# Gate and up projections of two token tiles by one level of Strassen's scheme, in an fp32 mixture-of-experts kernel

### What is the reference?

```python
# x: (64, 64, 256); Wg, Wu: (8, 256, 1024); Wd: (8, 1024, 256); Sg, Su, Sd: the same without the first axis
g = jnp.einsum('bsd,edf->ebsf', h, Wg)
u = jnp.einsum('bsd,edf->ebsf', h, Wu)
expert_outs = jnp.einsum('ebsf,efd->ebsd', jax.nn.silu(g) * u, Wd)
expert_output = jnp.einsum('be,ebsd->bsd', gating_probs, expert_outs)
shared = jnp.einsum('bsf,fd->bsd', jax.nn.silu(h @ Sg) * (h @ Su), Sd)
return x + (1.0 - sg) * expert_output + sg * shared      # sg: one number per sequence
```

### What was edited?

Two token tiles are handled together. With the weight blocks A11, A12 (gate, for the two halves of the model width) and A21, A22 (up), and the token blocks B11, B21 (first tile) and B12, B22 (second tile), the four sums gate and up of both tiles are a 2x2 by 2x2 block product. It is made of seven block products instead of eight, from sums S1 to S4 of weight blocks and T1 to T4 of token blocks. VectorE makes these sums, and they are split into high part and remainder like the rest. Where two results need one product, ScalarE copies its PSUM bank to another bank, and the next products are accumulated on top of that copy (`start=False`); one product (P7) is copied to SBUF, and VectorE adds it to the up sums. The four banks of `gu_ps` have one buffer each, and the four down sums take the other four banks. A unit is now one slice of two tiles; there are 288.

The down products are issued two units late. Seven token operands of a pair take more room than SBUF has for all pairs: two pairs are kept, and split tokens and the accumulated output go to DRAM and come back for each expert (3.67 MB and 1 MB for a pair). The next expert's weights are summed and split in three successive units for each slice, written to DRAM, and loaded into their place when the old slice is done. VectorE and ScalarE do the splitting that GpSimd did, and all loops are unrolled.

The diff, cut to its core:

```diff
+S1, S2, S3, S4, A11, A12, A22, D1, D2, A21 = range(10)
+NOPER = 9
+NRAW = 6
+B11, T3, T1, B21, T2, B22, T4 = range(7)
+NX = 7
...
+        gu_ps = ctx.enter_context(nc.psum_tensor("gu_ps", [P, 4, TB], F32))
+        down_ps = ctx.enter_context(nc.psum_tensor("down_ps", [P, 2, K, TB], F32))
+        x_scratch = nc.dram_tensor("x_scratch", [NP, P, NX * 2 * TB], F32, kind="Internal").ap()
+        w_scratch = nc.dram_tensor("w_scratch", [NF, 2, P, NOPER * P], F32, kind="Internal").ap()
+        acc_scratch = nc.dram_tensor("acc_scratch", [NP, P, 2 * K * TB], F32, kind="Internal").ap()
...
+            e, s = divmod(k, NF)
+            first = (e - 1) * NP * NF + NF + 3 * s
+            return first, first + 1, first + 2
+        prepared = {}
+        for k in range(NF, NE * NF):
+            for what, n in zip(("sum", "hi", "lo"), prep_units(k)):
+                prepared[what, n] = k
...
+            def load_slot(k):
+                e, s = divmod(k, NF)
+                n = (e * NP - 1) * NF + s
+                sp.wait_ge(p_done[3], n + 1)
+                sp.wait_ge(d_done[0], n + 1)
+                sp.wait_ge(d_done[1], n + 1)
+                sp.wait_ge(split_hi_stored, 16 * (k - NF + 1))
+                sp.dma_start(w_hi[:, s].bitcast(F32), w_scratch[s, 0]).then_inc(slot_landed[s], 16)
+                sp.wait_ge(split_lo_stored, 16 * (k - NF + 1))
+                sp.dma_start(w_lo[:, s].bitcast(F32), w_scratch[s, 1]).then_inc(slot_landed[s], 16)
...
+            def product(bank, a, b, n, first):
+                s, x = n % NF, n // NF % 2
+                out = gu_ps[:, bank, :]
+                c = slice(a * P, (a + 1) * P)
+                nc.tensor.matmul(out, w_hi[:, s, c], xop[:, x, b, 0], start=first, stop=False, skip_group_check=True)
+                nc.tensor.matmul(out, w_lo[:, s, c], xop[:, x, b, 0], start=False, stop=False, skip_group_check=True)
+                return nc.tensor.matmul(out, w_hi[:, s, c], xop[:, x, b, 1], start=False, stop=True,
+                                        skip_group_check=True)
...
+            for n in range(NU + LAG):
+                m = n - LAG
+                g, f = divmod(n, NF)
+                e = g // NP
+                if n < NU:
+                    if e == 0 and g == 0:
+                        pe.wait_ge(wlo_pool, f + 1)
+                    elif g % NP == 0:
+                        pe.wait_ge(slot_landed[f], 32 * e)
+                    if f == 0 and g >= NP:
+                        pe.wait_ge(x_landed[g % 2], 16 * ((g - NP) // 2 + 1))
+                    token_wait(n, B11)
+                    if n > 0:
+                        pe.wait_ge(s1_done, n)
+                    product(BX, A11, B11, n, True).then_inc(p_done[1], 1)
+                if m >= 0:
+                    down_wait(0, m)
+                    down(0, 0, m)
+                if n < NU:
+                    if g == 0:
+                        pe.wait_ge(wlo_dve, f + 1)
+                    token_wait(n, T3)
+                    if n > 0:
+                        pe.wait_ge(p7_copied, n)
+                    product(BV, S3, T3, n, True).then_inc(p_done[7], 1)
+                    token_wait(n, T2)
+                    pe.wait_ge(p1_copied, n + 1)
+                    product(BY, S2, T2, n, False).then_inc(p_done[6], 1)
+                if m >= 0:
+                    down(0, 1, m).then_inc(d_done[0], 1)
+                if n < NU:
+                    token_wait(n, B21)
+                    product(BX, A12, B21, n, False).then_inc(p_done[2], 1)
+                    token_wait(n, T1)
+                    pe.wait_ge(u_copied, n + 1)
+                    product(BY, S1, T1, n, False).then_inc(p_done[5], 1)
+                    token_wait(n, T4)
+                    product(BZ, A22, T4, n, False).then_inc(p_done[4], 1)
+                if m >= 0:
+                    down_wait(1, m)
+                    down(1, 0, m)
+                    down(1, 1, m).then_inc(d_done[1], 1)
+                if n < NU:
+                    token_wait(n, B22)
+                    pe.wait_ge(u2_done, n + 1)
+                    product(BY, S4, B22, n, False).then_inc(p_done[3], 1)
 
...
+            for n in range(NU + 1):
+                m = n - 1
+                g, f = divmod(n, NF)
+                if n < NU:
+                    act.wait_ge(p_done[1], n + 1)
+                    if n > 0:
+                        act.wait_ge(s2_done, n)
+                    nc.scalar.copy(gu_ps[:, BY, :], gu_ps[:, BX, :]).then_inc(p1_copied, 1)
+                    act.wait_ge(p_done[6], n + 1)
+                    if n > 0:
+                        act.wait_ge(u1_done, n)
+                    nc.scalar.copy(gu_ps[:, BZ, :], gu_ps[:, BY, :]).then_inc(u_copied, 1)
+                    act.wait_ge(p_done[7], n + 1)
+                    nc.scalar.copy(p7_sb[:], gu_ps[:, BV, :]).then_inc(p7_copied, 1)
+                if m >= 0:
+                    round_h(0, m)
+                    round_h(1, m)
+                if n < NU:
+                    act.wait_ge(p_done[2], n + 1)
+                    if n >= 2:
+                        act.wait_ge(hlo_done[0], n - 1)
+                    nc.scalar.activation(h1[:, n % 2], gu_ps[:, BX, :], ACT.Silu).then_inc(s1_done, 1)
+                    if n + 2 < NF:
+                        hi_raws(n + 2)
+                        hi_sums(n + 2)
+                    if ("hi", n) in prepared:
+                        hi_raws(prepared["hi", n])
+                        hi_sums(prepared["hi", n])
+                    act.wait_ge(p_done[3], n + 1)
+                    if n >= 2:
+                        act.wait_ge(hlo_done[1], n - 1)
+                    nc.scalar.activation(h2[:, n % 2], gu_ps[:, BY, :], ACT.Silu).then_inc(s2_done, 1)
+                    if g + 1 < NP and f >= 4:
+                        tokens(g + 1, f - 4)
...
+            def weight_sums(k):
+                def blk(b):
+                    return stage[:, k % 2, b * P:(b + 1) * P]
+                dve.wait_ge(raw_landed[k % 2], 16 * (k // 2 + 1))
+                nc.vector.tensor_tensor(blk(S1), blk(A21), blk(A22), ALU.add).then_inc(s_done, 1)
+                minus(blk(S3), blk(A11), blk(A21), s_done)
+                dve.wait_ge(s_done, 4 * k + 1)
+                minus(blk(S2), blk(S1), blk(A11), s_done)
+                dve.wait_ge(s_done, 4 * k + 3)
+                minus(blk(S4), blk(A12), blk(S2), s_done)
...
+            for n in range(NU + LAG + 2):
+                g, f = divmod(n, NF)
+                last_of = n % NF == NF - 1
+                if n >= 3 and (n - 3) % NF == NF - 1:
+                    scale(1, n - 3)
+                if n + 2 < NF:
+                    weight_sums(n + 2)
+                if ("sum", n) in prepared:
+                    weight_sums(prepared["sum", n])
+                if n < NU:
+                    dve.wait_ge(p_done[5], n + 1)
+                    dve.wait_ge(p7_copied, n + 1)
+                    if n >= 2:
+                        dve.wait_ge(h_done[1], n - 1)
+                    nc.vector.tensor_tensor(u2[:, n % 2], p7_sb[:], gu_ps[:, BY, :], ALU.add).then_inc(u2_done, 1)
+                if n >= 2 and (n - 2) % NF == NF - 1:
+                    scale(0, n - 2)
+                if 1 <= n <= NU:
+                    rest_h(0, n - 1)
+                if n < NU:
+                    dve.wait_ge(p_done[4], n + 1)
+                    if n > 0:
+                        dve.wait_ge(h_done[0], n)
+                    nc.vector.tensor_tensor(u1[:], p7_sb[:], gu_ps[:, BZ, :], ALU.add).then_inc(u1_done, 1)
+                if 1 <= n <= NU:
+                    rest_h(1, n - 1)
+                if n < NU:
+                    dve.wait_ge(s1_done, n + 1)
+                    dve.wait_ge(u1_done, n + 1)
+                    nc.vector.tensor_tensor(h1[:, n % 2], u1[:], h1[:, n % 2], ALU.mult).then_inc(h_done[0], 1)
+                    dve.wait_ge(s2_done, n + 1)
+                    nc.vector.tensor_tensor(h2[:, n % 2], u2[:, n % 2], h2[:, n % 2], ALU.mult).then_inc(h_done[1], 1)
+                if n >= 2 and (n - 2) % NF == NF - 1:
+                    accumulate(0, n - 2)
+                if n >= 3 and (n - 3) % NF == NF - 1:
+                    accumulate(1, n - 3)
+                if n + 2 < NF:
+                    lo_sums(n + 2)
+                if ("lo", n) in prepared:
+                    lo_sums(prepared["lo", n])
+                    lo_raws(prepared["lo", n])
+                if n == 1:
+                    coefficients()
+                if g + 1 < NP and f >= 4:
+                    tokens(g + 1, f - 4)
...
-    w = np.concatenate([columns(wg, sg), columns(wu, su), down], axis=3)
+    w = np.concatenate([gate, up[:, :, :, 1:], down, up[:, :, :, :1]], axis=3)
```

More of the change, by code:

```diff
@@ L36 @@
 WARM = 9
-def not_first(b):
-    return not (isinstance(b, int) and b == 0)
+BX, BY, BZ, BV = range(4)
+S1, S2, S3, S4, A11, A12, A22, D1, D2, A21 = range(10)
[3 more added lines that the diff above has]
```

(289 more changed lines are left out.)

242 lines of the change are left out of this document (76 added, 166 removed).

### What does the profiler show before the change?

One profiled execution on the slowest core, in us unless ns is written; L12 is line 12 of the kernel. 1 busy time (PEld: TensorE's weight loads), 2 busy tenths in 40 slices (PEclk: granted clock), 3 DMA queues, 4 the chain that ended last, 5 costly groups with the idle time before them and its releaser, 6 DMA issues.

```text
span 2370.3 us, 29688 instructions
## 1 busy us (share of the span) xinstructions
PE 2359.4 (100%) x10383; PEld 1951.0 (82%) x10383; DVE 996.1 (42%) x1322; ACT 706.4 (30%) x1159; POOL 288.2 (12%) x153
## 2 busy tenths in 40 slices
PE   8999999999999999999999999999999999999999
PEld 6888888888888888888888888888888888888887
DVE  7334444344443444443444434444434444344443
ACT  2222222222323232223222222222222323232222
POOL 6000500031000500050001300050003200050000
PEclk9999999999999999999999999999999999999999
DMA  4000100000000100010000100010000000000000
GB/s 182 0 0 0 53 0 0 0 28 25 0 0 0 53 0 0 0 46 7 0 0 7 46 0 0 0 53 0 0 0 27 27 0 0 0 0 18 18 18 18
DMA packets 13398, 37.07 MB, mean 16 GB/s; under 512 B 1616, under 2 KB 1744, under 8 KB 13392
## 3 DMA queue, kind: packets, MB, share of 16 engines
q1 hardware_dynamic: 13104, 36.48, 4.7%
q10 hardware_dynamic: 288, 0.52, 0.1%
HBM read 32.80 MB, written 4.19 MB: 16 GB/s over the span
## 4 chain that ended last, share of the span: by engine, by line
PE 98%; DVE 1%; DMA 0%; issue 0%; ACT 0%; SPq 0%; DVEq 0%; ACTq 0%
PE g_ps L195 11%; PE g_ps L196 11%; PE g_ps L197 11%; PE down_ps L195 11%; PE u_ps L196 11%; PE u_ps L197 11%; PE u_ps L195 11%; PE down_ps L197 11%; PE down_ps L196 11%; DVE w_lo L353 0%; DVE h_lo L336 0%; DMA w_stage<-w 0%; DVE h L333 0%; ACT h_hi L293 0%; DVE coef L370 0%
## 5 line engine op out<-in xcount | busy, mean ns | idle before, releaser
L333 DVE TENSOR_TENSOR h<-u_ps,h 128x512 f32<-128x512 f32 x575 | 397.2, 691 | 954.3 <-PE u_ps L197 954.3
L293 ACT CAST h_hi<-h 128x512 fp32r<-128x512 f32 x575 | 357.2, 621 | 893.8 <-DVE h L333 893.8
L336 DVE TENSOR_TENSOR h_lo<-h,h_hi 128x512 fp32r<-128x512 f32 x575 | 413.8, 720 | 395.0 <-ACT h_hi L293 395.0
L289 ACT ACTIVATE h<-g_ps 128x512 f32<-128x512 f32 x575 | 344.0, 598 | 756.4 <-PE g_ps L197 756.4
L195 PE MATMUL down_ps<-h_hi,w_hi 128*128 128x512 f32 x1154 | 449.2, 389 | 4.3 <-DVE scaled L345 3.3
L197 PE MATMUL down_ps<-h_hi,w_lo 128*128 128x512 f32 x1154 | 448.9, 389 | 0.0
L195 PE MATMUL g_ps<-x_hi,w_hi 128*128 (+1 forms) x1150 | 448.4, 390 | 0.4 <-DVE w_lo L353 0.2
L196 PE MATMUL down_ps<-h_lo,w_hi 128*128 128x512 f32 x1154 | 448.7, 389 | 0.0
L196 PE MATMUL g_ps<-x_lo,w_hi 128*128 (+1 forms) x1150 | 447.8, 389 | 0.0
L197 PE MATMUL g_ps<-x_hi,w_lo 128*128 (+1 forms) x1150 | 447.6, 389 | 0.0
L195 PE MATMUL u_ps<-x_hi,w_hi 128*128 (+1 forms) x1150 | 447.4, 389 | 0.0
(11 more groups left out here) (43 smaller groups left out, 601.2 us busy)
## 6 DMA issues: line engine op xcount, KB each, us to landing
w_stage<-w SPq DMA_DIRECT2D x71, 384.0 KB, 3.0
out_acc<-x_t SPq DMA_DIRECT2D x7, 512.0 KB, 12.7
out<-out_acc SPq DMA_DIRECT2D x7, 512.0 KB, 2.6
out<-out_acc SPq DMA_DIRECT2D x2, 256.0 KB, 2.1
out_acc<-x_t ACTq DMA_DIRECT2D x1, 256.0 KB, 3.3
w_stage<-w ACTq DMA_DIRECT2D x1, 256.0 KB, 4.2
out_acc<-x_t SPq DMA_DIRECT2D x1, 256.0 KB, 4.0
gates<-gating SPq DMA_DIRECT2D x1, 256.0 KB, 8.2
```

What stands on the lines that cost most here:

```text
L289: nc.scalar.activation(h[:, s % 2, :], g_ps[:, s % 2, :], ACT.Silu).then_inc(silu_done, 1)
L293: nc.scalar.copy(h_hi[:, s % 2, :], h[:, s % 2, :]).then_inc(h_hi_done, 1)
L333: nc.vector.tensor_tensor(h[:, s % 2, :], u_ps[:, s % 2, :], h[:, s % 2, :], ALU.mult).then_inc(h_done, 1)
L336: nc.vector.tensor_tensor(h_lo[:, s % 2, :], h[:, s % 2, :], h_hi[:, s % 2, :].bitcast(F32), ALU.subtract).then_inc(h_lo_done, 1)
```

### How long did it take before?

| | |
|---|---|
| time, median of 3 runs | 2372.24 us (2370.68 to 2372.68) |
| span of the profiled execution | 2370.3 us |
| VectorE busy | 996.1 us, 42% |
| ScalarE busy | 706.4 us, 30% |
| GpSimd busy | 288.2 us, 12% |
| moved by DMA | 37.07 MB, 16 GB/s over the span |
| TensorE waited for other engines | 3.3 us on VectorE's scaling of a down sum, 1.5, 0.9 and 0.2 us on three other waits |

### Did it help?

The kernel now needs 5.8% less time.

The changed kernel takes 2233.72 us (median of 4 runs, 2233.55 to 2236.43) against 2372.05 us beside it: a ratio of 0.942, 95% interval 0.941 to 0.944, so 138 us less. The forecast of 2200 us was 34 us too low, inside its range.

A forecast was written before the change was run, and what follows sets the result against it. The prediction took TensorE to bound the kernel, busy all of the span with 98% of the chain. It summed 2155 us of matmuls, 12 of waits and 33 for start and end to 2200 us, range 2180 to 2250.

The forecast's parts named there:

- The saving: TensorE's matmul stream: 9504 matmuls instead of 10368 at the same distance, 2155 us instead of 2350, 196 us saved.
- The other engines fit: ScalarE and VectorE within each 7.48 us unit: about 4.3 and 4.2 us of regular work, seeding copies hidden behind other matmuls.
- The rival forecast: Single-buffered banks: every unit's wait for a copy or addition exposed by 0.75 us, 216 us, about 2416 us; slower given 0.05.
- Start and end: Both ends of the kernel: start grows by about 12 us; with the old start and undivided last chain, about 33 us together.
- the term of 12 us for TensorE's waits: Steady state: TensorE waits little, about 12 us in all, mostly at units where VectorE also scales and accumulates or splits weights.

### Why was the prediction right, and where it fell short?

The kernel went from 2372 to 2234 us. The main cause is what was forecast: Strassen's scheme with seven products takes three of every 36 matmuls away, and TensorE's stream of matmuls is what the time consists of.

- **The saving.** 864 matmuls at 0.2267 us were to save 196 us. A unit of 33 takes 7.48 us in the changed kernel, 0.2267 us a matmul, and with one product computed twice, so 36 matmuls again, the kernel took 2410 us, 176 us more than the changed kernel and 39 more than the kernel before. The seven products made the gain; the rest of the scheme costs time.
- **The other engines fit.** Seven ScalarE operations of about 0.62 us and six VectorE operations of about 0.7 us were to fit into 7.48 us, with the seeding copies hidden behind other matmuls. They measured 0.57 to 0.63 and 0.68 to 0.69 us, and in the middle TensorE is busy without a gap. That this rests on the order was shown: with the first down block moved from before P7 to behind P6, so that only 0.68 us of matmuls cover the first copy, the kernel took 2323 us, 90 more. The rival forecast, a ring of exposed waits in every unit and 2416 us, did not come about, but that one displaced block would have cost two thirds of the gain.
- **Start and end.** They were put at 33 us, with 12 us more at the start than before. In the first 60 us 159 matmuls ran where 265 fit, 24 us; the 9 of them that are warm-up make 2 us more, and TensorE's last matmul starts at 2224.76 us, 6.8 us before the end of the span (2231.8) when its 0.23 us is taken off: 33 us, as forecast. The growth at the start was 11 us.
- **The step that failed** is the term of 12 us for TensorE's waits, "mostly at the crowded units", where VectorE scales sums or splits weights. Those cost little: eight waits for the scaling, 3.7 us in all, and with the slower restarts about 0.8 us for each, 6.5 us. What was missed is the preparation of the next token pair in the last four units of the first three groups. Between 60 and 240 us 168 matmuls fewer ran than fit, 38 us. So the term measured 38 + 6.5 = 45 us instead of 12, and these 33 us are the 34 us that the sum was short by, within 1 us. The mechanism of the forecast held; the size of this term, and the place where it arises, did not.

Why it cost so much: ScalarE rounds token sums that VectorE makes at the end of its own unit, and had these steps in front of the copy that seeds P6; the copy came behind them and waited with them (between 30 and 240 us ScalarE waited 20.5 us for the sums and TensorE 26.0 us for the copy, at most 4.9 us at a time). With nothing changed but these steps of ScalarE, each one unit later and in front of a silu that waits for TensorE anyway, the kernel took 2197.14 us: 36.6 us came back, with all the work left in, and between 60 and 240 us the rows show 785 matmuls instead of 631. With GpSimd's part of the preparation nearly taken out and the order left, only 7.3 us came back (2226.43 us). So it was the order and not the amount of work. Of the 38 us, TensorE idled 27.1 us (180 minus 50.50, 51.43 and 50.97); the other 11 us are matmuls at a longer distance. Behind the wait of 4.93 us they started 0.43 us apart (76.28, 76.71), the lower clock level of 1.2 GHz, and the granted clock was 0.94, 0.94 and 0.97 in these three stretches. By the Trainium skill, page "TensorE: Matmul & The Clock Gate", section "Part 1: The HAM clock gate", the throttled state is the default and activity releases it; the trace agrees as far as it goes, with 0.43 us after the wait and 0.2267 from 82 us on.

The sum as it stands: 195.9 saved; 38.1 lost in the three preparations, 11.1 at the start, 6.5 at the scaling waits, and about 1.6 at the end (6.8 us without matmuls against 5.2 in the kernel before, 4.9 behind its last matmul and 0.3 ahead of its last step, which was cut into halves). That makes 138.6 us; the two profiled executions differ by 138.5 us.

### What carries over to other kernels?

When TensorE bounds a kernel, fewer matmuls can be worth most of their count times the distance between two starts, even if sums, copies and spilled operands add much work elsewhere (here 138 of 196 us came, and 174 with ScalarE's steps moved, while VectorE went from 996 to 1443 us busy and ScalarE from 706 to 1188); but lay the unit out in time and see that every hand-over has another product to hide behind, with some tenths of a microsecond to spare. Add up an engine's work by unit, and then read its program in order as well: an early instruction that waits for a late result of another engine holds up everything behind it, and a fitting total does not show that. Side work that depends on another engine belongs one unit later, next to a wait that the engine has anyway.

### What did the runs show of the hardware?

- VectorE's operations with two SBUF inputs took 1.78 and 1.75 us while GpSimd worked, and 0.69 and 0.68 us in the same place when GpSimd's operations were cut to 8 columns. An addition with one input from PSUM kept its 0.68 us beside a GpSimd operation (at 67.24 us), and none of the 64 additions of this kind in the first 300 us took more than 0.69 us. By the Trainium skill, page "GPSIMD Engine Reference", section "Key points", GpSimd shares its SBUF interfaces with VectorE, and operations with two SBUF inputs contend; the trace agrees, and gives the size.
- A matmul that waits for another engine costs more than the wait. With the first down block moved behind P6, the matmul that waited had its own weight load start only with it and took 0.50 us instead of 0.39, and the next one started 0.34 us after it instead of 0.2267: a wait of 0.14 us in every unit so became 0.26 us.
- 389 MB of DMA traffic, 174 GB/s on average and up to 319 GB/s in a stretch of 60 us, left the distance of matmuls at 0.2267 us.
- ScalarE copies 128x512 fp32 from PSUM bank to PSUM bank in 570 ns, and from PSUM to SBUF in 594 ns.
- The granted clock in the rows is not always the clock of the matmuls: the first 60 us of the changed kernel show 1.00 although its first products ran at 0.43 us.
